# Two units' score rows spread together, from separate halves of TensorE's rows, in a two-layer graph attention kernel

## The chip, the cores and the metric

The kernel runs on all 8 NeuronCores of one Trainium2 chip, two of the 16 graphs on each core, with no traffic between cores. The metric is the device time of the slowest core, in microseconds (us).

## What is computed

Two graph attention layers, each with a residual and a layer norm, on x of 16 x 1024 x 512 (float32) and an adjacency of 16 x 1024 x 1024. The part that the change touches is the second layer:

```python
h = jnp.einsum('bnf,hfo->bhno', x, W)          # 8 heads of 64
s1 = jnp.einsum('bhno,ho->bhn', h, a1)
s2 = jnp.einsum('bhno,ho->bhn', h, a2)
e = jax.nn.leaky_relu(s1[..., :, None] + s2[..., None, :], negative_slope=0.2)
attn = jax.nn.softmax(jnp.where(adj > 0, e, NEG_INF), axis=-1)
h_prime = jnp.einsum('bhnm,bhmo->bhno', attn, h)
x = _layernorm(x + h_prime_with_heads_side_by_side)
```

The exponential of the leaky ReLU takes one of two product forms, by the sign of s1 + s2. So the kernel sums the neighbours' rows once with all edges (`all1`) and once with those edges alone for which s1 > -s2 (`sums1`); both sums together give the softmax numerator and, in a 65th column of ones, its denominator.

## The kernel before

Each engine has one instruction stream, cut into stages (`project1`, `spread`, `gates`, ...). The order of the stages on each engine is written out by hand in the table `ORDER`; `run` walks through it. Engines meet through semaphores alone. TensorE works in order, so a stage that waits holds up all behind it.

Layer 0 fills the first third of the span, then `project1` multiplies the normed rows by layer 1's weights, with `split_x1` (transposes of x, and a split into a high and a low fp32r part) ahead of each. Then comes the long part: 2 graphs x 16 units, a unit being one head and one half (512) of the target nodes. A unit m of these 32 is worked on as follows.

- `spread` (TensorE, `spread_scores`, L1227 to L1238): a row of the 512 scores s1 of this head is copied to all 128 partitions, by one matmul of the head's selector `pick` (128x128, ones in the two rows of that head) with `s_rows` (128x512, fp32r). It goes to PSUM bank `ps_b[m % 2]`.
- `gates` (VectorE, L1031): 8 instructions of 128x512 compare that bank with -s2 and multiply with the adjacency, and write `gate[m % 2]` (SBUF). The first of a unit waits for its spread and for the sums of unit m-2; the last raises `gate_ready`.
- `sums1` (TensorE, L1279): 4 groups of 8 matmuls, gate (128x128 as weights) with 260 columns of `xs`. They wait for `gate_ready`. Their banks are `ps_four[2:4]` and `ps_y`.
- `all1` (TensorE, L1255): 2 such groups per unit with the adjacency as weights, into the one bank `ps_ax`; ScalarE empties it (L819) before the next group may start (`ax_ready`).
- `evict1`, `all1`, `divide1` (ScalarE), `combine1`, `add1`, `weigh1`, `split_xw` (GpSimd, the latter two with ScalarE) scale, add up and divide.

The score rows come about once for each graph. `lay1` (VectorE) writes s1 of 8 tiles into `s_cols` twice, at columns 0 and 32 of each tile's 48. `rows1` on TensorE (L1225) transposes four tiles into one bank, ScalarE's `rows1` (L765) copies the bank rounded to fp32r, and VectorE's `rows1_low` (L997) overwrites the 8 rows from partition 32 with the rest that the rounding lost. With `pick`'s two ones per head the matmul adds high and low part. `pick` comes from `pick_raw`, which GpSimd fills after it has waited for the weights of layer 0 (L540 to L545).

```python
ps_b = [ps_four[:, i, :] for i in range(2)]
ps_rows = [ps_ax, ps_xt_flat]
```

`top1`, `turn_top1`, `spread_top1` and `factors` make the maximum over s2 per head and what is scaled by it; for graph 1 they and `rows1` use the bank `ps_xt_flat`, which is otherwise free in the long part, except for the last unit's last two sums.

Of the kernel before, what the change touches and what calls it, by code (L numbers as in the profile page):

```python
# [15 lines left out]
P = 128  # L16
# [3 lines left out]

ORDER = {
# [75 lines left out]
def streams(B, T, H):  # L97
# [57 lines left out]
        "rows1_low": [(b, half) for b in range(B) for half in range(2)],  # L155
# [14 lines left out]
        "spread": units,  # L170
# [4 lines left out]
def program(nc, xT, x, adjT, W_r, a_rows, W_rows, v_rows, out, x1_d):  # L175
# [14 lines left out]
    SC = 48  # L190
# [4 lines left out]
    with ExitStack() as ctx:  # L195
# [17 lines left out]
        ident = sb("ident", [P, P], F32)  # L213
        a_bc = sb("a_bc", [P, d], F32)
# [55 lines left out]
        pick_raw = x_res[:, T + 2:T + 4, :].rearrange("p a (h m) -> p (a h) m", m=P)  # L270
# [20 lines left out]
        ps_b = [ps_four[:, i, :] for i in range(2)]  # L291
# [17 lines left out]
        pick_raw_ready = sem("pick_raw_ready")  # L309
# [48 lines left out]
        s_rows_hi_ready = sem("s_rows_hi_ready")  # L358
# [85 lines left out]

        def products(n):
            return n % 2 if n < T else 1 + (n + 1) % 2
# [15 lines left out]
        def _(sp):  # L462
# [19 lines left out]
            def load_rows(b, k):  # L482
                m = b * T + k
                if m == 0:
                    sp.wait_ge(pick_ready, 1)
                if m >= ROWS:
                    sp.wait_ge(x1_stored[m % ROWS], 16 * (m // ROWS))
                sp.dma_start(rows[m % ROWS], x[b, k * P:(k + 1) * P, :]).then_inc(rows_loaded[m % ROWS], 16)
# [39 lines left out]
        def _(pool):  # L528
# [11 lines left out]
            pool.wait_ge(w0_ready, KC)  # L540
            pool.memset(pick_raw, 0.0).then_inc(pick_raw_ready, 1)
            for i in range(2):
                pool.wait_ge(pick_raw_ready, i + 1)
                pool.affine_select(out=pick_raw, in_=pick_raw, compare_op=ALU.not_equal, fill=1.0, base=-32 * i,
                                   pattern=[[-1, H], [0, P]], channel_multiplier=1).then_inc(pick_raw_ready, 1)  # L545
# [66 lines left out]

            def weigh1(b, h):
# [36 lines left out]
            def add1(b, n):  # L650
# [3 lines left out]
                if h == 0:  # L654
# [7 lines left out]
            run("gpsimd", {"leaky": leaky, "weigh0": weigh0, "narrow": narrow, "elu": add_elu,  # L662
                 "scale0": lambda b, g: scale_of_norm(b * TH + g),
                 "scale1": lambda b, g: scale_of_norm((B + b) * TH + g),
                 "ones": ones, "products1": products1, "weigh1": weigh1, "split_xw": split_xw, "factors": factors, "combine1": combine1, "add1": add1})

        @block.scalar
        def _(act):
# [650 lines left out]
```

## Time and profile before

| | us |
|---|---|
| median of 3 runs (lowest, highest) | 385.06 (384.49, 386.21) |
| the profiled execution | 382.76 |
| its span, first to last instruction, slowest core (core 6) | 380.6 |
| spans of the 8 cores | 378.0 to 380.6 |
| TensorE busy | 363.2 (95%) |
| VectorE busy | 319.7 (84%) |
| ScalarE busy | 257.9 (68%) |
| GpSimd busy | 297.6 (78%) |

Times of instructions are on core 6. PE is TensorE's matmuls, PEld its weight loads, DVE VectorE, ACT ScalarE, POOL GpSimd. A matmul's duration in the profile includes a modelled way through the array, and matmuls overlap, so its cost in a stream is read from start to start. Where a row merges several matmuls, the next row's start less its own is what they took.

### The profile page before, as it was taken

The numbers are of one execution on the slowest core, as the hardware profiler recorded it, in microseconds if no ns is written. First come the engines' busy times: TensorE is split into PE (matmuls) and PEld (weight loads), VectorE is DVE, ScalarE is ACT, GpSimd is POOL, SyncE is SP. The second block draws the span as 40 slices with busy tenths as digits, with TensorE's granted clock in tenths as the row PEclk, the third lists the DMA queues.
The fourth block names the chain that finished last, engine by engine and source line by source line (L and its number), as shares of the span: only waits on it lengthen the run. The fifth ranks groups of instructions, "written<-read, shape, count | busy, mean of one in ns | idle before, by whom it ended". The sixth has DMA issues, their size and how long they took to land.

```text
span 380.6 us, 7829 instructions; the slowest of 8 cores (378.0 to 380.6 us)
## 1 busy us (share of the span) xinstructions
PE 363.2 (95%) x2775; PEld 350.0 (92%) x2775; DVE 319.7 (84%) x594; ACT 257.9 (68%) x716; POOL 297.6 (78%) x283
## 2 busy tenths in 40 slices
PE   7998999999999998999999999999999999999980
PEld 5787779999999998999999999999999999999980
DVE  2376778997878786699999998999999999998974
ACT  4353452259355563663678789699999888978994
POOL 1525478587677997989699799998999999988772
PEclk9999999999999999999999999999999999999997
DMA  8879745526386445230000000000000520000005
GB/s 202 232 227 228 237 150 167 126 98 220 127 198 219 151 142 164 83 84 0 3 3 2 0 2 0 3 3 0 3 2 28 143 54 29 29 28 29 1 29 193
DMA packets 16454, 34.61 MB, mean 91 GB/s; under 512 B 1952, under 2 KB 1952, under 8 KB 16416
## 3 DMA queue, kind: packets, MB, share of 16 engines
q1 hardware_dynamic: 14112, 25.73, 22.3%
q10 hardware_dynamic: 2304, 8.39, 8.0%
q8 instruction: 22, 0.36, 0.4%
q14 instruction: 16, 0.13, 0.1%
HBM read 25.72 MB, written 8.39 MB: 90 GB/s over the span
## 4 chain that ended last, share of the span: by engine, by line
PE 77%; DVE 12%; DMA 5%; issue 2%; ACT 2%; POOL 1%; ACTq 0%; SPq 0%; DVEq 0%; POOLq 0%
PE ps_four L1279 14%; PE ps_pair L1255 14%; PE ps_y L1279 13%; PE ps_y L1182 9%; DVE gate L1031 7%; PE ps_pair L1182 4%; DMA hh<-adjT 4%; PE ps_four L1155 2%; PE ps_y L1206 2%; PE ps_y L1213 2%; PE ps_y L1212 2%; PE ps_y L1214 2%; PE ps_y L1207 2%; PE ps_y L1208 2%; PE ps_four L1157 2%; PE ps_four L1156 2%
## 5 line engine op out<-in xcount | busy, mean ns | idle before, releaser
L1031 DVE SCALAR_TENSOR_TENSOR gate<-ps_four,fac,at 128x512 fp32r<-128x512 f32 x256 | 171.6, 741 | 6.4 <-PE ps_y L1279 6.0
L1255 PE MATMUL ps_pair<-xs,at 128*128 128x260 f32 x512 | 73.6, 286 | 0.0
L1279 PE MATMUL ps_four<-xs,gate 128*128 128x260 f32 x512 | 68.5, 283 | 0.2 <-DVE gate L1031 0.2
L1255 PEld LDWEIGHTS ps_pair<-xs,at 128*128 128x128 f32 x512 | 67.0, 188 | 0.7
L1279 PE MATMUL ps_y<-xs,gate 128*128 128x260 f32 x496 | 67.5, 282 | 0.0
L1279 PEld LDWEIGHTS ps_four<-xs,gate 128*128 128x128 f32 x512 | 64.6, 188 | 0.6 <-DVE gate L1031 0.5
L1279 PEld LDWEIGHTS ps_y<-xs,gate 128*128 128x128 f32 x496 | 63.8, 188 | 0.6
L819 ACT ACTIVATE ax<-ps_pair,fac 128x130 f32<-128x130 f32 x128 | 40.5, 374 | 18.2 <-PE ps_pair L1255 17.7
L646 POOL TENSOR_TENSOR ev<-ev,ax 128x520 f32<-128x520 f32 (+1 forms) x32 | 37.9, 1185 | 7.6 <-ACT ax L819 3.3
L629 POOL TENSOR_TENSOR xs<-xw,xs 128x1040 fp32r<-128x1040 f32 x16 | 36.0, 2249 | 3.7 <-ACT xs L804 3.7
L643 POOL TENSOR_TENSOR ev<-ev 128x520 f32<-128x520 f32 (+1 forms) x32 | 35.0, 1093 | 0.9 <-ACT ev L842 0.9
L858 ACT ACTIVATE ev<-ev,rden 128x64 f32<-128x64 f32 x124 | 33.2, 357 | 1.4 <-DVE rden L1074 1.2
L563 POOL TENSOR_TENSOR xw<-wh,frp 128x520 f32<-128x520 f32 x16 | 19.9, 1251 | 17.7 <-DVE xs_sum L916 9.6
L733 ACT ACTIVATE x_res<-x_res,nbias,rstd 128x512 f32<-128x512 f32 x31 | 24.1, 811 | 14.2 <-DVE nbias L962 14.0
L555 POOL TENSOR_TENSOR rows_in<-wh,a_bc 128x512 f32<-128x512 f32 x16 | 21.6, 1365 | 13.8 <-DVE frp L889 12.2
L839 ACT ACTIVATE ev<-ps_four,fac 128x130 f32<-128x130 f32 x64 | 22.2, 375 | 7.3 <-PE ps_four L1279 5.8
L610 POOL TENSOR_TENSOR ev<-hh,ev 128x1024 f32<-128x1024 f32 x12 | 26.3, 2208 | 1.0 <-ACT hh L756 0.7
L623 POOL TENSOR_TENSOR xw<-hh,p 128x780 f32<-128x780 f32 x16 | 24.5, 1531 | 2.6 <-ACT p L770 2.2
L660 POOL TENSOR_TENSOR x_res<-x_res,ev 128x256 f32<-128x256 f32 (+1 forms) x32 | 23.2, 730 | 3.7 <-ACT ev L858 3.7
L576 POOL TENSOR_TENSOR x_res<-x_res,rows_in 128x512 f32<-128x512 f32 x16 | 20.5, 1298 | 6.8 <-DMA x_res<-x 5.4
L684 ACT ACTIVATE xT_hi<-hh 128x512 fp32r<-128x512 f32 x16 | 10.0, 631 | 21.0 <-PE ps_four L1157 10.4
L1155 PE MATMUL ps_four<-w,xT_hi 128*128 128x512 f32 x56 | 22.4, 399 | 1.7 <-DVE xT_lo L876 1.7
(159 smaller groups left out, 846.9 us busy)
## 6 DMA issues: line engine op xcount, KB each, us to landing
hh<-adjT ACTq DMA_DIRECT2D x16, 512.0 KB, 5.0
x_res<-x_scratch SPq DMA_DIRECT2D x24, 256.0 KB, 4.1
hh<-xT SPq DMA_DIRECT2D x16, 256.0 KB, 6.0
x_res<-x SPq DMA_DIRECT2D x16, 256.0 KB, 3.1
x_scratch<-x_res SPq DMA_DIRECT2D x16, 256.0 KB, 2.5
out<-x_res SPq DMA_DIRECT2D x16, 256.0 KB, 2.5
x_res<-W_r SPq DMA_DIRECT2D x4, 256.0 KB, 6.1
x_res<-W_rows SPq DMA_DIRECT2D x4, 256.0 KB, 6.6
```

What stands on the lines that cost most here:

```text
L610: pool.tensor_tensor(prod[products(n)].rearrange("p (v h o) -> p v h o", v=2, h=H), hh[b][:, j, :, 0:d].unsqueeze(1).broadcast_to([P, 2, H ...
L623: pool.tensor_tensor(xw[:, 0:S, :, :], hh[b][:, 0:S, h, :].unsqueeze(2).broadcast_to([P, S, 2, C]), p12[b][:, 0:S, :, h].unsqueeze(3).broa ...
L629: pool.tensor_tensor(xs[:, n % Q, :, 1:4:2, :], xw[:, :, :, :], xs[:, n % Q, :, 0:4:2, :].bitcast(F32), ALU.subtract).then_inc(xs_ready, 1)
L643: pool.tensor_tensor(e[:, :, 0:2, :], e[:, :, 0:2, :], e[:, :, 2:4, :], ALU.add).then_inc(ev2_ready, 1)
L646: pool.tensor_tensor(e[:, :, 0:2, :], e[:, :, 0:2, :], ax[n // 2 % 2][:, 0:tiles(m), head, :, :], ALU.add).then_inc(ax_added, 1)
L819: ins = act.activation(ax[j % 2][:, i, e, :, :], ps_ax[:, e * 2 * C:(e + 1) * 2 * C].rearrange("p (a c) -> p a c", a=2), ACT.Copy, scale=f ...
L858: ins = act.activation(e[:, i, 3, 0:d], e[:, i, 2, 0:d], ACT.Copy, scale=rden[m % EV][:, i:i + 1])
L1031: ins = dve.scalar_tensor_tensor(out=gate[m % 2][:, u, :], in0=ps_b[m % 2], scalar=fac[b][:, 0, u, h:h + 1], in1=at32[:, u, half * NH:(hal ...
L1155: pe.matmul(y, hi[:, k, :], w0_hi[:, k, :], start=(k == 0), stop=False)
L1182: mm = pe.matmul(ps_sum[s % 3][:, 0:Q * C], at0[b][:, j, c * P:(c + 1) * P], xs0[:, j, part, g * Q:(g + 1) * Q, :], start=(j == 0 and part ...
L1255: mm = pe.matmul(ps_ax[:, 0:4 * C], at32[:, u, c * P:(c + 1) * P], xs[:, s:s + 2, u, 2:4, :].rearrange("p s a c -> p s (a c)"), start=(u = ...
L1279: mm = pe.matmul(gated_sum(M)[:, 0:4 * C], gate[m % 2][:, u, i * P:(i + 1) * P], xs[:, (b * H + h) % Q, u, :, :].rearrange("p a c -> p (a ...
```

## The change

One `spread` stage now does two units, m and m+1. The selector and the score rows are read in two halves: unit m from partitions 0 to 63, unit m+1 from partitions 64 to 127. So there are two matmuls with 64 rows each, side by side, into two different banks of now three; the third is `ps_xt_flat`. `ORDER` has 16 `spread` entries where it had 32.

The split in high and low is moved ahead of the transposes. `lay1` writes the rounded scores at columns 0 and 64 (ScalarE) and what the rounding lost at columns 32 and 96 (GpSimd), now 40 columns per tile. `rows1_low` is gone from VectorE. `pick` is one copy of a 128x8 table that VectorE sums up from the identity at the start; GpSimd's three instructions for `pick_raw` are gone. As `ps_xt_flat` is now in the ring, TensorE waits before the maximum's transpose of graph 1 for the gates of unit 5 and before the score rows of graph 1 for the gates of unit 11. The order of the stages was written anew around this.

```diff
-        "spread": units,
+        "spread": [(b, n) for b in range(B) for n in range(0, U, 2)],
-    SC = 48
+    SC = 40
-        ps_b = [ps_four[:, i, :] for i in range(2)]
+        ps_b = [ps_four[:, 0, :], ps_four[:, 1, :], ps_xt_flat]
...
+    by_tile = [s_cols[:, o:o + T * SC].rearrange("p (t c) -> p t c", t=T) for o in (0, P // 2)]
...
 # GpSimd
-            pool.wait_ge(w0_ready, KC)
-            pool.memset(pick_raw, 0.0).then_inc(pick_raw_ready, 1)
-            for i in range(2):
-                pool.wait_ge(pick_raw_ready, i + 1)
-                pool.affine_select(out=pick_raw, ...)
+            def lay1(b, _):
+                for i, cols in enumerate(by_tile):
+                    pool.wait_ge(hi_laid, b * len(by_tile) + i + 1)
+                    pool.tensor_tensor(cols[:, :, 32:32 + H], s_both[b][:, :, 0:H], cols[:, :, 0:H], ALU.subtract
+                                       ).then_inc(laid_ready, 1)
 # ScalarE
+            def lay1(b, _):
+                act.wait_ge(s_ready, (b + 1) * T)
+                if b > 0:
+                    act.wait_ge(s_turned, 2 * b)
+                for cols in by_tile:
+                    act.activation(cols[:, :, 0:H].bitcast(F32R), s_both[b][:, :, 0:H], ACT.Copy).then_inc(hi_laid, 1)
-                act.activation(s_rows[b][:, half, :], ps_rows[b], ACT.Copy).then_inc(s_rows_hi_ready, 1)
+                act.activation(s_rows[b][:, half, :], ps_rows[b], ACT.Copy).then_inc(s_rows_ready, 1)
 # VectorE
+            dve.tensor_reduce(head_one[:, :], ident[:, :].rearrange("p (a c) -> p c a", c=32)[:, 0:H, :], AX.X, ALU.add)
-            def lay1(b, _): ...
-            def rows1_low(b, half): ...
 # gates
-                    ... in0=ps_b[m % 2] ...
+                    ... in0=ps_b[m % 3] ...
 # TensorE
             def rows1(b, half):
+                if b > 0:
+                    pe.wait_ge(gate_ready, LAST_BEFORE_ROWS + 1)
             def spread_scores(b, n):
-                h, half, _ = unit(b, n)
                 m = b * U + n
...
+                pe.wait_ge(s_rows_ready, max(2 * b + unit(b, n)[1] + 1, turned(m)))
+                if m > LAST_BEFORE_TOP + 2:
+                    pe.wait_ge(s2_sh_ready, 2)
                 if m - 1 > 0:
                     pe.wait_ge(gate_ready, m - 1)
-                pe.matmul(ps_b[m % 2], pick[:, h, :], s_rows[b][:, half, :], start=True, stop=True).then_inc(spread, 1)
+                for i in range(2):
+                    h, half, _ = unit(b, n + i)
+                    rows_of = slice(i * P // 2, (i + 1) * P // 2)
+                    pe.matmul(ps_b[(m + i) % 3], pick[rows_of, h, :], s_rows[b][rows_of, half, :], start=True, stop=True).then_inc(spread, 1)
```

Around the start of the long part TensorE's order changes as follows (`A` is a group of `all1`, `S3#0` the first group of `sums1` of unit 3):

```
before: project1#9  rows1#0 project1#10 split spread#0 spread#1 split project1#11 .. rows1#1 ..
after:  project1#9  spread_top1 project1#10 rows1#0 split split project1#11 spread(0,1) split ..
before: S0#0 A S0#1 A S0#2 A spread#2 spread#3 S0#3 S1#0 ..
after:  S0#0 spread(2,3) A S0#1 A S0#2 S0#3 S1#0 A S1#1 A S1#2 A S1#3 A S2#0 spread(4,5) ..
```

Places in TensorE's order where just one group of `sums1` stands between two of `all1`: 7 before, 15 after. Of the eight new ones five lie in units 0 to 13, two in units 17 and 19, one in unit 27.

## Rows read from the trace of the kernel before

**Rows 1.** The page's head and its first part.
```profile
span 380.6 us, 7829 instructions; the slowest of 8 cores (378.0 to 380.6 us)
PE 363.2 (95%) x2775; PEld 350.0 (92%) x2775; DVE 319.7 (84%) x594; ACT 257.9 (68%) x716; POOL 297.6 (78%) x283
```
**Rows 2.** Busy time by stretch: PE, PEld, DVE, ACT, POOL, clock, DMA share, GB/s.
```profile
175.00:268.00 93.00, 93.00 (x755) 92.10 (x755) 87.16 (x147) 75.36 (x251) 83.49 (x75) 1.00 0.01 1
268.00:300.00 32.00, 31.75 (x258) 31.33 (x258) 31.83 (x57) 29.85 (x92) 29.39 (x29) 1.00 0.12 33
300.00:368.00 68.00, 68.00 (x556) 67.52 (x555) 63.43 (x115) 58.91 (x199) 59.77 (x64) 1.00 0.11 37
```
**Rows 3.** TensorE's groups, shapes apart.
```profile
L1255 PE MATMUL ps_pair<-xs,at 128*128 128x260 f32 x512 | 73.6, 286 | 0.0
...
L1238 PE MATMUL ps_four<-s_rows,pick 128*128 128x512 f32 x32 | 12.1, 397 | 0.0
```
**Rows 4.** TensorE in order of time, around units 7 and 8: start, us, what.
```profile
217.95 1.12 PE L1279 MATMUL ps_y<-xs,gate 128*128 128x260 f32 x8
218.91 0.63 PE L1238 MATMUL ps_four<-s_rows,pick 128*128 128x512 f32 x2
219.38 1.13 PE L1255 MATMUL ps_pair<-xs,at 128*128 128x260 f32 x8
...
226.11 0.60 PE L1225 MATMUL ps_pair<-ident,s_cols 128*128 128x128 f32 x4
226.47 1.22 PE L1255 MATMUL ps_pair<-xs,at 128*128 128x260 f32 x8
227.52 0.64 PE L1279 MATMUL ps_four<-xs,gate 128*128 128x260 f32 x4
```
**Rows 5.** TensorE in order of time, within `project0`.
```profile
21.91 0.39 PE L1155 MATMUL ps_four<-w,xT_hi 128*128 128x512 f32 x1
22.14 0.39 PE L1156 MATMUL ps_four<-w,xT_hi 128*128 128x512 f32 x1
```
**Rows 6.** TensorE in order of time, `rows1#0` and the `project1` behind it.
```profile
154.73 0.60 PE L1225 MATMUL ps_pair<-ident,s_cols 128*128 128x128 f32 x4
155.08 0.36 PE L1206 MATMUL ps_y<-w,xT_hi 128*128 128x256 f32 x1
155.28 0.28 PE L1207 MATMUL ps_y<-w,xT_hi 128*128 128x256 f32 x1
155.40 0.28 PE L1208 MATMUL ps_y<-w,xT_lo 128*128 128x256 f32 x1
```
**Rows 7.** TensorE in order of time, first groups of the long part.
```profile
175.06 1.12 PE L1279 MATMUL ps_four<-xs,gate 128*128 128x260 f32 x8
176.02 1.13 PE L1255 MATMUL ps_pair<-xs,at 128*128 128x260 f32 x8
176.98 1.11 PE L1279 MATMUL ps_four<-xs,gate 128*128 128x260 f32 x8
177.96 1.21 PE L1255 MATMUL ps_pair<-xs,at 128*128 128x260 f32 x8
179.01 1.12 PE L1279 MATMUL ps_y<-xs,gate 128*128 128x260 f32 x8
```
**Rows 8.** VectorE in order of time; in brackets its idle time before.
```profile
164.93 2.06 DVE L1031 SCALAR_TENSOR_TENSOR gate<-ps_four,fac,at 128x512 fp32r<-128x512 f32 x3
...
267.59 5.36 DVE L1031 SCALAR_TENSOR_TENSOR gate<-ps_four,fac,at 128x512 fp32r<-128x512 f32 x8 [0.35 <-PE ps_y L1279]
...
328.22 5.36 DVE L1031 SCALAR_TENSOR_TENSOR gate<-ps_four,fac,at 128x512 fp32r<-128x512 f32 x8 [0.61 <-PE ps_y L1279]
```
**Rows 9.** The chain of waits, around 299 us.
```profile
298.88 0.75 DVE gate L1031
299.62 0.04 issue
299.67 2.20 PE ps_four L1279 x16
```
**Rows 10.** The instructions of `rows1_low`: duration min/median/max, first and last start.
```profile
L997 DVE TENSOR_TENSOR s_rows<-ps_pair,s_rows x4: 683/683/684, 156.8 to 266.6; 8x512 fp32r<-8x512 f32 x4
```
**Rows 11.** GpSimd in order of time, at the start.
```profile
12.03 2.33 POOL L544 TENSOR_SCALAR_AFFINE_SELECT x_res<-x_res 128x1024 f32<-128x1024 f32 x2
...
15.80 2.35 POOL L555 TENSOR_TENSOR rows_in<-wh,a_bc 128x512 f32<-128x512 f32 x2 [1.44 <-ACT wh L693]
```

More of the change, by code:

```diff
@@ L18 @@
 EPS = 1e-5
+LAST_BEFORE_TOP = 5
+LAST_BEFORE_ROWS = 11
 ORDER = {
@@ L154, in streams @@
         "lay1": batches,
-        "rows1_low": [(b, half) for b in range(B) for half in range(2)],
         "gates": [(0, (0, 0, 2)), (0, (0, 2, 5)), (0, (0, 5, 8)), (0, (1, 0, 3)), (0, (1, 3, 6)), (0, (1, 6, 8)), (0, (2, 0, 4)), (0, (2, 4, 8)), (0, (3, 0, 4)), (0, (3, 4, 8)), (0, (4, 0, 4)), (0, (4, 4, 8)), (0, (5, 0, 4)), (0, (5, 4, 8)), (0, (6, 0, 4)), (0, (6, 4, 8)), (0, (7, 0, 4)), (0, (7, 4, 8)), (0, (8, 0, 4)), (0, (8, 4, 8)), (0, (9, 0, 4)), (0, (9, 4, 8)), (0, (10, 0, 4)), (0, (10, 4, 8)), (0, (11, 0, 4)), (0, (11, 4, 8)), (0, (12, 0, 4)), (0, (12, 4, 8)), (0, (13, 0, 4)), (0, (13, 4, 8)), (0, (14, 0, 4)), (0, (14, 4, 8)), (0, (15, 0, 4)), (0, (15, 4, 8)), (1, (0, 0, 4)), (1, (0, 4, 8)), (1, (1, 0, 4)), (1, (1, 4, 8)), (1, (2, 0, 4)), (1, (2, 4, 8)), (1, (3, 0, 4)), (1, (3, 4, 8)), (1, (4, 0, 4)), (1, (4, 4, 8)), (1, (5, 0, 4)), (1, (5, 4, 8)), (1, (6, 0, 4)), (1, (6, 4, 8)), (1, (7, 0, 4)), (1, (7, 4, 8)), (1, (8, 0, 4)), (1, (8, 4, 8)), (1, (9, 0, 4)), (1, (9, 4, 8)), (1, (10, 0, 4)), (1, (10, 4, 8)), (1, (11, 0, 4)), (1, (11, 4, 8)), (1, (12, 0, 2)), (1, (12, 2, 4)), (1, (12, 4, 6)), (1, (12, 6, 8)), (1, (13, 0, 2)), (1, (13, 2, 4)), (1, (13, 4, 6)), (1, (13, 6, 8)), (1, (14, 0, 2)), (1, (14, 2, 4)), (1, (14, 4, 6)), (1, (14, 6, 8)), (1, (15, 0, 2)), (1, (15, 2, 4)), (1, (15, 4, 6)), (1, (15, 6, 8))],
@@ L213, in program @@
         ident = sb("ident", [P, P], F32)
+        head_one = sb("head_one", [P, H], F32)
         a_bc = sb("a_bc", [P, d], F32)
@@ L269, in program @@
         w1_raw = x_res[:, 0:KC, :]
-        pick_raw = x_res[:, T + 2:T + 4, :].rearrange("p a (h m) -> p (a h) m", m=P)
         hp = [x_res[:, 0:T, :].rearrange("p h (t d) -> p h t d", t=T), hp1[:, :, :, :]]
@@ L308, in program @@
         ident_ready = sem("ident_ready")
-        pick_raw_ready = sem("pick_raw_ready")
+        head_ready = sem("head_ready")
         pick_ready = sem("pick_ready")
@@ L357, in program @@
         s_turned = sem("s_turned")
-        s_rows_hi_ready = sem("s_rows_hi_ready")
+        hi_laid = sem("hi_laid")
         s_rows_ready = sem("s_rows_ready")
@@ L443, in evictions, with turned @@
             return 2 * m + 2 if m < B * U - 2 else B * U + m - 1
+        by_tile = [s_cols[:, o:o + T * SC].rearrange("p (t c) -> p t c", t=T) for o in (0, P // 2)]
+        def turned(m):
+            return 2 * B if m > LAST_BEFORE_ROWS + 2 else 0
         def products(n):
@@ L484, in load_rows @@
                 if m == 0:
+                    sp.wait_ge(w0_ready, KC)
                     sp.wait_ge(pick_ready, 1)
@@ L538, in _ @@
             pool.memset(top_diag[:, :], 0.0).then_inc(const_ready, 1)
-            pool.wait_ge(w0_ready, KC)
-            pool.memset(pick_raw, 0.0).then_inc(pick_raw_ready, 1)
-            for i in range(2):
-                pool.wait_ge(pick_raw_ready, i + 1)
-                pool.affine_select(out=pick_raw, in_=pick_raw, compare_op=ALU.not_equal, fill=1.0, base=-32 * i,
-                                   pattern=[[-1, H], [0, P]], channel_multiplier=1).then_inc(pick_raw_ready, 1)
             pool.wait_ge(const_ready, 6)
@@ L664, in _ @@
                  "scale1": lambda b, g: scale_of_norm((B + b) * TH + g),
-                 "ones": ones, "products1": products1, "weigh1": weigh1, "split_xw": split_xw, "factors": factors, "combine1": combine1, "add1": add1})
+                 "ones": ones, "lay1": lay1, "products1": products1, "weigh1": weigh1, "split_xw": split_xw, "factors": factors, "combine1": combine1, "add1": add1})
         @block.scalar
@@ L700, in pick_heads @@
             def pick_heads(_, __):
-                act.wait_ge(pick_raw_ready, 3)
-                act.activation(pick[:, :, :], pick_raw, ACT.Copy).then_inc(pick_ready, 1)
+                act.wait_ge(head_ready, 1)
+                act.activation(pick[:, :, :], head_one[:, :].unsqueeze(2).broadcast_to([P, H, P]), ACT.Copy).then_inc(pick_ready, 1)
             def weigh_start(b, _):
@@ L863, in _ @@
                  "weigh0": weigh0, "elu": elu, "norm0": norm0, "norm1": norm1, "split_x1": split_x1, "scores1": scores1,
-                 "rows1": rows1, "factors": factors, "at_conv": at_conv, "moments1": moments1, "weigh1": weigh1, "split_xw": split_xw, "all1": all1,
+                 "lay1": lay1, "rows1": rows1, "factors": factors, "at_conv": at_conv, "moments1": moments1, "weigh1": weigh1, "split_xw": split_xw, "all1": all1,
                  "evict1": evict1, "divide1": divide1})
@@ L868, in _ @@
         def _(dve):
+            dve.wait_ge(ident_ready, 2)
+            dve.tensor_reduce(head_one[:, :], ident[:, :].rearrange("p (a c) -> p c a", c=32)[:, 0:H, :], AX.X, ALU.add
+                              ).then_inc(head_ready, 1)
             def load_w0(_, k):
@@ L974, in split_x1 @@
                                   ).then_inc(xT_lo_ready, 1)
-            by_tile = s_cols[:, 0:T * SC].rearrange("p (t c) -> p t c", t=T)
             s1_cols = [s_both[b][:, :, 0:H] for b in range(B)]
@@ L984, in sums_of_products1 @@
                                   ).then_inc(s_ready, 1)
-            def lay1(b, _):
-                dve.wait_ge(s_ready, (b + 1) * T)
-                if b > 0:
-                    dve.wait_ge(s_turned, 2 * b)
-                dve.tensor_scalar(by_tile[:, :, 0:H], s1_cols[b], 1.0, None, ALU.mult).then_inc(laid_ready, 1)
-                dve.tensor_scalar(by_tile[:, :, 32:32 + H], s1_cols[b], 1.0, None, ALU.mult).then_inc(laid_ready, 1)
-            def rows1_low(b, half):
-                m = 2 * b + half
-                dve.wait_ge(s_rows_hi_ready, m + 1)
-                low = slice(32, 32 + H)
-                dve.tensor_tensor(s_rows[b][low, half, :], ps_rows[b][low, :],
-                                  s_rows[b][low, half, :].bitcast(F32), ALU.subtract).then_inc(s_rows_ready, 1)
             def top1(b, _):
@@ L1030, in gates @@
                 for u in range(first, end):
-                    ins = dve.scalar_tensor_tensor(out=gate[m % 2][:, u, :], in0=ps_b[m % 2], scalar=fac[b][:, 0, u, h:h + 1],
+                    ins = dve.scalar_tensor_tensor(out=gate[m % 2][:, u, :], in0=ps_b[m % 3], scalar=fac[b][:, 0, u, h:h + 1],
                                                    in1=at32[:, u, half * NH:(half + 1) * NH].bitcast(F32),
@@ L1109, in _ @@
                  "weigh0": weigh0, "divide0": divide0, "low0": low0, "elu": elu, "stats0": stats0, "split_x1": split_x1,
-                 "rows1_low": rows1_low, "top1": top1, "lay1": lay1, "factors": factors, "gates": gates,
+                 "top1": top1, "factors": factors, "gates": gates,
                  "gated1": gated1, "finish1": finish1, "total1": total1, "stats1": stats1, "norm_last": norm_last, "most1": most1, "rest1": rest1,
@@ L1165, in turn_top @@
                     pe.wait_ge(xT_lo_ready, 2 * B * T)
+                    pe.wait_ge(gate_ready, LAST_BEFORE_TOP + 1)
                 pe.transpose(ps_top[n][:, 0:P], top_in[:, :], ident[:, :]).then_inc(top_turned, 1)
@@ L1219, in rows1 @@
                     pe.wait_ge(s2_sh_ready, b + 1)
-                    pe.wait_ge(laid_ready, 2 * (b + 1))
+                    pe.wait_ge(laid_ready, len(by_tile) * (b + 1))
                 if half == 1:
                     pe.wait_ge(s_rows_ready, 2 * b + half)
+                if b > 0:
+                    pe.wait_ge(gate_ready, LAST_BEFORE_ROWS + 1)
                 for i in range(TH):
@@ L1228, in spread_scores @@
             def spread_scores(b, n):
-                h, half, _ = unit(b, n)
                 m = b * U + n
-                if m < 2:
+                if m == 0:
                     pe.wait_ge(pick_ready, 1)
-                pe.wait_ge(s_rows_ready, 2 * b + half + 1)
-                if m == 0:
                     pe.wait_ge(elu_ready, B * T)
+                if m == 2:
+                    pe.wait_ge(xT_lo_ready, 2 * B * T)
+                pe.wait_ge(s_rows_ready, max(2 * b + unit(b, n)[1] + 1, turned(m)))
+                if m > LAST_BEFORE_TOP + 2:
+                    pe.wait_ge(s2_sh_ready, 2)
                 if m - 1 > 0:
                     pe.wait_ge(gate_ready, m - 1)
-                pe.matmul(ps_b[m % 2], pick[:, h, :], s_rows[b][:, half, :], start=True, stop=True).then_inc(spread, 1)
+                for i in range(2):
+                    h, half, _ = unit(b, n + i)
+                    rows_of = slice(i * P // 2, (i + 1) * P // 2)
+                    pe.matmul(ps_b[(m + i) % 3], pick[rows_of, h, :], s_rows[b][rows_of, half, :], start=True, stop=True).then_inc(spread, 1)
             def all1(b, k):
```

91 rows, old and new, of the table ORDER are left out of this document.

## The prediction, made before the changed kernel was run

> **What bounds the kernel now.** I began with the page's head: TensorE is busy for 95% of the span [rows 1]. The stretches say more: from 175 to 368 us, the part that the change aims at, it is busy for 192.75 of 193 us [rows 2]. As the modelled durations of matmuls overlap, that could hide short stalls, so I added up the starts. A group of 8 matmuls of 260 columns takes 0.96 us where nothing hinders it (217.95 to 218.91), two spreads take 0.47 us, four transposes with what follows 0.36 us [rows 4]. Over the long part: 128 groups of sums at 0.96 = 122.9, 64 groups with the adjacency at 0.97 = 62.1 (512 matmuls [rows 3]), 30 spreads at 0.235 = 7.1, two sets of transposes 0.7: together 192.8 us, between the first group at 175.06 [rows 7] and the end of the last near 368. There is nothing left over: each 0.1 us that TensorE is spared here, and not made to wait for elsewhere, is 0.1 us of the time.
>
> VectorE is the next in line. Eight gates take about 5.3 us, a unit of TensorE 6.0 us, so it mostly waits. But from 267.59 us, where it waited for TensorE, to 328.22, where it does again, it has no such wait [rows 8]; from 268 to 300 us it is busy for 31.83 of 32 us [rows 2]; and at 299.67 the chain of waits goes from its last gate of a unit to TensorE's sums [rows 9]. In these 32 us both engines are full and VectorE has the last word. What TensorE is spared there is lost.
>
> **The change, part by part.**
>
> Spreads. 32 matmuls of 512 columns stand in 16 places [rows 3], and two side by side take 0.47 us today [rows 4]. No matmul with 64 rows, and no two that run at once, is in the trace, so the cost c of a new pair is bounded by rows. Below: the two stream together, c = 0.235 us, one spread. Then a pair saves 0.235. The same 512 columns take 0.23 us in project0 [rows 5], so the lower end can't be lower. Above: they run one behind the other, 0.47, and each change between full and half rows costs what the one change of mode in the trace does: the first matmul behind transposes takes 0.20 us until the next starts, where 0.12 is usual, so 0.08 more [rows 6]. Twice that makes c = 0.63, a loss of 0.16 a pair. I take a value between: that the pair streams together, but the second one's weights are loaded once the first has started. A load must fit between two starts; the four transposes follow each other at 0.09 us [rows 6], the closest two loads in these rows. c = 0.235 + 0.09 = 0.325, round 0.33. A pair saves 0.14.
>
> Where it counts: of the 16 pairs some three stand in the stretch that VectorE bounds. 13 x 0.14 = 1.8 us, against 13 x 0.235 = 3.1 at the lower bound and 13 x -0.16 = -2.1 at the upper (with all 16 then, -2.6, as a loss isn't hidden there).
>
> The Trainium skill bears on both ends. TensorE: Matmul & The Clock Gate (Part 3, on packing small matmuls) says that matmuls in different row groups run concurrently, with starts about 4 ns apart; no run here shows it yet, and by it c would be at my lower bound.
>
> The rewritten order. In 15 places instead of 7 just one group of sums stands between two of all1. The bank ps_ax must be emptied in between, and the second such group takes 1.05 us (177.96 to 179.01) where the first took 0.96 [rows 7]: 0.08 more. Of the eight new places two lie in VectorE's stretch (units 17 and 19); six count: +0.5 us. If ScalarE is late by more, it is more; if the planner's new order spreads other waits better, nothing. I keep 0 to 1.2.
>
> VectorE's relief. rows1_low is four instructions of 0.683 us [rows 10], 2.7 us, and lay1's small copies go too. Two of the four stand before the long part and two ahead of a wait for TensorE at 267.59 [rows 8], so they are idle time given back and move no end: 0. It is worth something only if VectorE is late elsewhere. The stretch from 268 to 300 us holds none of them.
>
> lay1. Two small copies on ScalarE and two subtractions on GpSimd for each graph, of 128x64, must be done before rows1. For graph 1 they lie many units ahead: 0. For graph 0 GpSimd has to reach them after a product; the new order runs rows1#0 one project1 (24 x 0.12 = 2.9 us) later, so TensorE doesn't wait: 0. But the first spread comes those 2.9 us later too, and gates of unit 0 with it. Before, unit 0's gates ended near 167 us and TensorE took them at 175.06 [rows 7, 8]: 8 us of cover, of which later gates and the split_x1 and sums of products put ahead of them use some 5 to 6. Unit 1's gates have about 1 us of cover left. I put it at 0, with up to 1 us of loss.
>
> Ring and waits. The pair waits for the gates of unit m-2, as spread m did; unit m+1's bank is the third. Spread m+1 now comes earlier, so no gate waits for it. The waits of the maximum (gates of unit 5) and of the score rows (unit 11) stand behind sums that need the same gates; behind them on TensorE are sums and all1, which would stall if it were not so. 0. Only the chain transposes, ScalarE's copy, second transposes, copy, spread(14,15) has to fit into about one unit of sums (6 us); the two copies are about 0.6 us each. 0.
>
> pick. GpSimd loses 3.3 us of filling. Its next work waits for ScalarE at 15.80, 1.44 us after that filling had ended [rows 11]: 0. VectorE's added sum stands in front of its first work, while the first loads are still on their way: 0. SP's order differs by one load moved ahead of two others: 0.
>
> Sum: -1.8 + 0.5 = -1.3 us. The profiled execution took 382.76 us, of which 380.6 are the span [rows 1]; so its time becomes 381.5. The median of the runs, 385.06, lies 2.3 above it, and I carry that over: 383.8 us, -0.3%. About 0.5% (1.9 us) is what a measurement of this kernel can tell from no change, so this is "within".
>
> **Rivals.**
>
> 1. Fully side by side, weights hidden too. c = 0.235: -3.1 + 0.5 = -2.6, 382.5 us; 382.0 if the order costs nothing. For it: the weight loads run ahead of the matmuls today without a visible gap (they are busy for 92.10 of the 93 us up to 268 [rows 2]). Against: two loads ahead are needed at once. Chance 0.32.
>
> 2. The change doesn't do what it says: the halves run one behind the other at 0.47, no switch cost. 385.06 + 0.5 = 385.6 us. For it: nothing in the trace shows two matmuls together. Chance 0.14.
>
> 3. The other side: changing between full and half rows empties the array, twice per pair. It decides once c passes 0.47 + (1.9 - 0.5)/16 = 0.56 us. A full drain would be what a matmul lasts beyond its streaming: a 512-column one 0.39 with 0.23 from start to start [rows 5], so 0.16. Twice that on a concurrent pair is 0.325 + 0.32 = 0.65 us: 16 x 0.18 + 0.5 = +3.4, 388.5 us. For it: the 0.08 after transposes [rows 6]. Against: going into the transposes costs nothing. Chance 0.18. The Trainium skill's page TensorEngine Tiling (Array Packing), under Key Properties, states that a change of tiling mode drains TensorE; the trace has no such change to agree with.
>
> 4. VectorE or GpSimd late at the start of the long part or near the ps_ax waits, by 2 us or more, over any gain: about 386 to 387.5 us. Against: idle VectorE near every unit. Chance 0.06.
>
> My forecast, a pair between 0.28 and 0.42 us with the order's cost: 0.30; its own range is 383.0 to 384.8.
>
> **How the numbers follow.** Faster by over 0.5% (below 383.1): nearly all of rival 1 and a little of the forecast, 0.36. Slower by over 0.5% (above 387.0): rival 3 and part of 4, 0.21. Within: 0.43. Range for 8 in 10: from the lower bound without the order's cost and with a little of the stretch that VectorE bounds, 381.7, up into rival 3 as far as 388.0.
>
> **What the new profile would show.** The pair's cost: start of the matmul behind a pair less start of its first, 0.33 by my sum, 0.24, 0.47 or 0.65 by the rivals; and the gap between the two starts of a pair, about 0.09, near 0, or 0.23. The matmul behind a pair starting late with its weight load late would be a drain. Groups of all1 at 1.05 in 15 places. TensorE waiting for gates still between 290 and 300 us, for the same reason as now. The first group of sums at about 175. I am wrong if c is outside 0.28 to 0.42, if VectorE's stretch gives way (then 3 more pairs count), or if TensorE waits for unit 1's or 2's gates.

## The result, and the profile after

The changed kernel takes 388.46 us (median of 4 runs, 387.88 to 389.10); the kernel before takes 384.77 us in the runs beside it. The ratio is 1.0083, with a 95% interval of 1.0046 to 1.0121: slower by 0.8%. Every median and ratio here and below is taken over fast runs alone: in some executions of any of these kernels the cores of a die show a lower clock and the time is some per cent longer.

The page's head and first part for the changed kernel, to be held against [rows 1]:

```profile
span 386.7 us, 7811 instructions; the slowest of 8 cores (381.5 to 386.7 us)
PE 368.8 (95%) x2775; PEld 349.6 (90%) x2775; DVE 318.4 (82%) x587; ACT 259.5 (67%) x720; POOL 295.0 (76%) x284
```

VectorE and GpSimd do less than before, and TensorE still sets the pace. Spans scatter from core to core before the long part, so I measure on one stretch: from the first to the last start of a matmul of `sums1` into `ps_four`. That row for the kernel before and then for the changed one (number of matmuls, duration in ns as min/median/max, first and last start in us):

```profile
L1279 PE MATMUL ps_four<-xs,gate x512: 277/282/387, 175.1 to 367.7; 128*128 128x260 f32 x171
```
```profile
L1291 PE MATMUL ps_four<-xs,gate x512: 277/282/389, 178.3 to 374.2; 128*128 128x260 f32 x171
```

192.6 us became 195.9. On the other cores it is 192.4 to 193.2 before and 195.9 or 196.0 after, so 3.4 us of the 3.7 that the kernel lost are in this stretch, alike on all cores. The later first start, 178.3 here, is not: it is 173.0 to 178.3 over the cores, and 172.7 to 177.2 in e5 below, which is the kernel before up to that point.

Now one pair, TensorE in order of time around 194 us in the changed kernel, matmuls first and then weight loads (`64*128` marks those with 64 rows):

```profile
193.24 0.64 PE L1291 MATMUL ps_four<-xs,gate 128*128 128x260 f32 x4
193.82 0.50 PE L1250 MATMUL ps_four<-s_rows,pick 64*128 64x512 f32 x1
193.82 0.50 PE L1250 MATMUL ps_pair<-s_rows,pick 64*128 64x512 f32 x1
194.25 1.22 PE L1291 MATMUL ps_four<-xs,gate 128*128 128x260 f32 x8
195.31 0.88 PE L1291 MATMUL ps_y<-xs,gate 128*128 128x260 f32 x6
```
```profile
193.81 0.18 PEld L1250 LDWEIGHTS ps_four<-s_rows,pick 64*128 64x128 f32 x1
193.82 0.18 PEld L1250 LDWEIGHTS ps_pair<-s_rows,pick 64*128 64x128 f32 x1
194.25 1.01 PEld L1291 LDWEIGHTS ps_four<-xs,gate 128*128 128x128 f32 x8 [0.24 <-issue]
195.19 0.91 PEld L1291 LDWEIGHTS ps_y<-xs,gate 128*128 128x128 f32 x7
```

The two halves do start together, at 193.82, and so do their weight loads. But neither load came ahead of its matmul, nor did the first full-row one behind them (194.25 and 194.25), as a load within the stream does (195.19 for the matmul at 195.31). The four matmuls before them take 0.58 us (193.24 to 193.82) where 0.48 is usual, the pair holds the array for 0.43, and the next eight take 1.06 (194.25 to 195.31) where 0.96 is usual [rows 4]. The other fourteen pairs of the stretch look alike: 0.42 to 0.44 us each, with both groups around them longer by 0.08 to 0.11. So a pair costs 0.10 + 0.43 + 0.10 = 0.63 us. Two full-row spreads cost 0.47 [rows 4].

The other loss is a wait of TensorE that the stretch did not have. The row of the waits (us in total, times, longest), and with it VectorE and then GpSimd in order of time (changed kernel, around 321 us):

```profile
PE ps_four L1291 <- DVE gate L1034: 0.9, 1, 0.9
```
```profile
316.20 5.34 DVE L1034 SCALAR_TENSOR_TENSOR gate<-ps_pair,fac,at 128x512 fp32r<-128x512 f32 x8
321.45 0.17 DVE L1077 RECIPROCAL rden<-ev 128x4 f32<-128x4 f32 x1
321.54 1.89 DVE L980 SCALAR_TENSOR_TENSOR nbias<-mv,rstd 128x2 f32<-128x2 f32 x1
```
```profile
321.16 2.25 POOL L636 TENSOR_TENSOR xs<-xw,xs 128x1040 fp32r<-128x1040 f32 x1
```

An instruction on 128x2 elements (`shift1`) takes 1.89 us: it starts just behind GpSimd's `split_xw` and ends with it. In the kernel before, the same instruction started 0.05 us ahead of `split_xw` and took 0.13 us:

```profile
316.53 0.13 DVE L962 SCALAR_TENSOR_TENSOR nbias<-mv,rstd 128x2 f32<-128x2 f32 x1
```
```profile
316.58 2.25 POOL L629 TENSOR_TENSOR xs<-xw,xs 128x1040 fp32r<-128x1040 f32 x1
```

The gates behind it come later for it, and TensorE, which in the kernel before waited 0.2 us for gates (at 299.67 [rows 9]), waits 0.9 us at 328.8.

### The profile page after: what moved, and what is told of

Read it like the earlier page. It is cut to its first block, busy times and chain, and to the rows that moved or that the text cites. A ratio compares the mean times of both kernels' runs of the same rounds, so it can differ in the third digit from the quotient of the medians.

```text
span 386.7 us, 7811 instructions; the slowest of 8 cores (381.5 to 386.7 us)
## 1 busy us (share of the span) xinstructions
PE 368.8 (95%) x2775; PEld 349.6 (90%) x2775; DVE 318.4 (82%) x587; ACT 259.5 (67%) x720; POOL 295.0 (76%) x284
## 4 chain that ended last, share of the span: by engine, by line
PE 77%; DMA 9%; DVE 7%; ACT 2%; issue 2%; POOL 1%; SPq 0%; ACTq 0%; DVEq 0%; POOLq 0%
PE ps_pair L1267 16%; PE ps_four L1291 15%; PE ps_y L1291 15%; PE ps_y L1186 6%; DMA hh<-adjT 4%; PE ps_pair L1186 3%; DMA x_res<-x_scratch 3%; DVE gate L1034 3%; PE ps_four L1158 2%; PE ps_four L1160 2%; PE ps_four L1159 2%; PE ps_y L1210 2%; PE ps_y L1216 2%; PE ps_y L1212 2%; PE ps_y L1211 2%; PE ps_y L1217 2%
## 5 line engine op out<-in xcount | busy, mean ns | idle before, releaser
L1034 DVE SCALAR_TENSOR_TENSOR gate<-ps_four,fac,at 128x512 fp32r<-128x512 f32 x176 | 118.4, 740 | 7.1 <-PE ps_y L1291 6.3
L1267 PE MATMUL ps_pair<-xs,at 128*128 128x260 f32 x512 | 74.5, 288 | 0.0
L1291 PEld LDWEIGHTS ps_y<-xs,gate 128*128 128x128 f32 x496 | 62.4, 188 | 1.0 <-issue 1.0
L1034 DVE SCALAR_TENSOR_TENSOR gate<-ps_pair,fac,at 128x512 fp32r<-128x512 f32 x80 | 53.7, 742 | 4.4 <-PE ps_y L1291 3.5
```

Of the source, the lines that this page charges most:

```text
L1034: ins = dve.scalar_tensor_tensor(out=gate[m % 2][:, u, :], in0=ps_b[m % 3], scalar=fac[b][:, 0, u, h:h + 1], in1=at32[:, u, half * NH:(hal ...
L1267: mm = pe.matmul(ps_ax[:, 0:4 * C], at32[:, u, c * P:(c + 1) * P], xs[:, s:s + 2, u, 2:4, :].rearrange("p s a c -> p s (a c)"), start=(u = ...
L1291: mm = pe.matmul(gated_sum(M)[:, 0:4 * C], gate[m % 2][:, u, i * P:(i + 1) * P], xs[:, (b * H + h) % Q, u, :, :].rearrange("p a c -> p (a ...
```

## The experiments

All are on 8 cores. "Stretch" is the one above; before it is 192.5, changed 195.9.

### e1_full_rows: the changed kernel with full-row spreads

```diff
-                    rows_of = slice(i * P // 2, (i + 1) * P // 2)
-                    pe.matmul(ps_b[(m + i) % 3], pick[rows_of, h, :], s_rows[b][rows_of, half, :], ...)
+                    pe.matmul(ps_b[(m + i) % 3], pick[:, h, :], s_rows[b][:, half, :], ...)
-            dve.tensor_reduce(head_one[:, :], ident[:, :].rearrange(...)
+            dve.tensor_reduce(head_one[:, :], ident[:, 0:P // 2].rearrange(...)
```

> The changed kernel with everything kept (order, three banks, the split ahead of the transposes) but its 32 spread matmuls on all 128 rows again; the table for pick has its ones in the lower half alone, so each still picks one head. Theory 1, changing between full and half rows costs: a pair takes 0.63 us from the traces of the changed kernel and two full-row spreads take 0.47, so the stretch from the first to the last group of sums in ps_four (192.5 us before, 195.9 changed, on every core) becomes 195.9 - 15 x 0.16 = 193.5, and the time 388.5 - 2.6 = 385.9. Theory 2, the new order and its waits cost it: stretch stays at 195.9, time at 388.5. Full-row spreads 0.235 us from start to start.

Measured: 386.03 us, ratio to before 1.0035 (1.0006 to 1.0065). The stretch is 194.3 us (194.2 to 194.4 over the cores). TensorE in the chain of waits around a pair, and its row of waits (us in total, times, longest):

```profile
304.20 0.97 PE ps_pair L1266 x8
305.17 0.23 PE ps_four L1249
305.40 0.23 PE ps_pair L1249
305.64 0.98 PE ps_y L1290 x8
```
```profile
PE ps_four L1290 <- DVE gate L1034: 1.3, 2, 1.1
```

With full rows the two spreads cost 0.47 us again and the groups around them are back at 0.97. 1.6 of the 3.4 us are gone, not the 2.4 that 15 times 0.16 gave. The missing 0.7 us is TensorE waiting for VectorE's gates. The same two rows of TensorE, first in the changed kernel and then in e1:

```profile
303.34 1.22 PE L1267 MATMUL ps_pair<-xs,at 128*128 128x260 f32 x8
304.39 2.08 PE L1291 MATMUL ps_four<-xs,gate 128*128 128x260 f32 x16
```
```profile
299.70 1.20 PE L1266 MATMUL ps_pair<-xs,at 128*128 128x260 f32 x8
301.06 2.19 PE L1290 MATMUL ps_four<-xs,gate 128*128 128x260 f32 x16 [0.16 <-DVE gate L1034]
```

Counted from the stretch's first start, the first of these rows begins 1.57 us earlier in e1 (123.5 against 125.0), which is ten pairs at 0.16. But e1 then takes 1.36 us to the next row where the changed kernel takes 1.05, and 2.02 for that one where it takes 1.93 (to 303.08 and to 306.32): it has caught up with VectorE and gives 0.4 us back. In the same way it loses 0.1 near 312 and 0.2 at 325.6, where the wait behind `shift1` is longer by that much. The rest, 1.8 us against the kernel before, is not the rows.

### e2_same_half: both matmuls of a pair on the lower half

```diff
-                    rows_of = slice(i * P // 2, (i + 1) * P // 2)
+                    rows_of = slice(0, P // 2)
```

> The changed kernel, but both matmuls of a pair read the lower half of the rows, so they can't run side by side. Theory 1 (the two halves do run together in the changed kernel, the loss is the change of mode around them): the second one adds its whole streaming, 0.22 us: a pair takes 0.85, the stretch 195.9 + 15 x 0.22 = 199.2 us, the time 391.9. Theory 2 (they never ran together and 0.43 is two in a row): nothing changes, 388.5. The starts of the two would be 0.22 us apart instead of 0.00.

Measured: 391.44 us, ratio 1.0154 (1.0108 to 1.0201). The stretch's row, and TensorE in order of time around one pair:

```profile
L1291 PE MATMUL ps_four<-xs,gate x512: 277/282/388, 178.3 to 377.6; 128*128 128x260 f32 x171
```
```profile
193.01 1.11 PE L1291 MATMUL ps_four<-xs,gate 128*128 128x260 f32 x8
194.06 0.50 PE L1250 MATMUL ps_four<-s_rows,pick 64*128 64x512 f32 x1
194.40 0.39 PE L1250 MATMUL ps_pair<-s_rows,pick 64*128 64x512 f32 x1
194.72 1.22 PE L1291 MATMUL ps_four<-xs,gate 128*128 128x260 f32 x8
195.78 1.12 PE L1291 MATMUL ps_y<-xs,gate 128*128 128x260 f32 x8
```

The stretch is 199.3 us, 199.2 expected. The second matmul now starts 0.34 us behind the first (0.22 expected), and the pair holds the array for 0.66 us (194.06 to 194.72) instead of 0.43: 0.23 more, one streaming. So the halves of the changed kernel do run side by side, and what is saved by that is 0.23 us a pair.

### e3_before_half_rows: the kernel before, each spread on half the rows

```diff
-                pe.matmul(ps_b[m % 2], pick[:, h, :], s_rows[b][:, half, :], ...)
+                pe.matmul(ps_b[m % 2], pick[0:P // 2, h, :], s_rows[b][0:P // 2, half, :], ...)
```

> The kernel before with one edit: each of its 32 spreads reads the lower 64 rows alone (the high and low score rows both lie there), so each is a single half-row matmul among full-row ones. Theory 1 (two changes of mode cost 0.4 us whatever lies between them): each spread takes about 0.63 us where it took 0.235; where two stood side by side they share one pair of changes (4 such places in the long part, and the first). About 26 entries x 0.4 = +10 us in the long part, 202.5 instead of 192.5, and the time 385 + 10.5 = 395.5. Theory 3 (the cost is that of two matmuls at once: two weight loads, two banks written): a single half-row matmul costs as a full one, 385.

Measured: 394.57 us, ratio 1.0266 (1.0227 to 1.0306). The stretch's row and TensorE around a single spread:

```profile
L1279 PE MATMUL ps_four<-xs,gate x512: 277/282/389, 177.0 to 379.7; 128*128 128x260 f32 x171
```
```profile
194.59 1.11 PE L1279 MATMUL ps_y<-xs,gate 128*128 128x260 f32 x8
195.63 0.49 PE L1238 MATMUL ps_four<-s_rows,pick 64*128 64x512 f32 x1
196.05 1.24 PE L1255 MATMUL ps_pair<-xs,at 128*128 128x260 f32 x8
197.13 1.12 PE L1279 MATMUL ps_four<-xs,gate 128*128 128x260 f32 x8
```

202.7 us, 202.5 expected. One half-row matmul alone costs what the pair does: 1.04 for the group before (194.59 to 195.63), 0.42 for itself, 1.08 for the group behind, which is 0.08 + 0.42 + 0.11 = 0.61 us. The 30 spreads of the stretch stand in 27 places there, so the 10.2 us make 0.38 for each. No second matmul, no third bank, no new order is in this kernel: about 0.4 us is the price of going from full to half rows and back, whether one half-row matmul lies between, two side by side, or two in a row (e2).

### e4_full_rows_spaced and e5_before_spaced: groups of all1 set apart

e4 is e1, e5 the kernel before; in both some groups of `all1` are moved behind one more group of sums on TensorE, so that of the close places (one group of sums between two of `all1`) 2 are left of 15 and 1 of 7. That takes 11 moves in e4 and 4 in e5, for example in e4:

```diff
-  ... all1 sums1 all1 sums1*3 ...
+  ... all1 sums1*2 all1 sums1*2 ...
```

> As e1_full_rows, and in 13 of the 15 places where one group of sums1 stands between two of all1, the second all1 is moved one group later in TensorE's order. Theory 1b (each such place costs 0.08 to 0.1 us, since the one bank ps_ax has to be emptied): stretch 13 x 0.09 = 1.2 us shorter than e1_full_rows less about three places in VectorE's stretch, so about 192.6; time 385.0. Rival: ScalarE's own order then holds things up and it is the same or longer.

> The kernel before with one edit to TensorE's order: in 6 of its 7 places where one group of sums1 stands between two of all1, the second all1 comes one group later. If such a place costs 0.08 us and nothing else moves, the stretch from the first to the last group of sums in ps_four is 192.0 instead of 192.5 us and the time the same within noise (384.6). Rival, from e4_full_rows_spaced where 13 such moves made ScalarE, whose own order was left, wait and then hold TensorE up: the stretch grows by 1 to 3 us.

Measured: e4 391.51 us (ratio 1.0182, 1.0146 to 1.0218), e5 387.64 us (1.0067, 1.0045 to 1.0089). The stretches are 197.7 to 198.5 and 194.7 to 195.1 us, so 4 and 2.3 us longer than without the moves. TensorE's waits in e4, then in e5:

```profile
PE ps_four L1291 <- DVE gate L1035: 2.3, 3, 1.1
PE ps_pair L1267 <- ACT ax L834: 1.6, 2, 0.8
PE ps_four L1291 <- ACT ev L857: 0.7, 1, 0.7
PE ps_y L1291 <- ACT ev L857: 0.6, 1, 0.6
```
```profile
PE ps_pair L1256 <- ACT ax L820: 1.6, 2, 0.8
PE ps_y L1280 <- ACT ev L843: 0.3, 1, 0.3
PE ps_four L1280 <- DVE gate L1032: 0.2, 1, 0.2
```

Both got longer, as the rival said, but mostly for another reason than the one that it gives. The moves left two groups of `all1` directly one behind the other in two places of each kernel, where the one bank `ps_ax` has to be emptied with no sums to fill the time. In e5:

```profile
181.05 1.13 PE L1256 MATMUL ps_pair<-xs,at 128*128 128x260 f32 x8
183.00 1.21 PE L1256 MATMUL ps_pair<-xs,at 128*128 128x260 f32 x8 [0.81 <-ACT ax L820]
```

The first takes 1.95 us to the next, where a close group takes 1.05. That happens twice in each kernel, 1.8 us of e5's 2.3 and of e4's 4. ScalarE's order, which was written for the old sequence, adds a wait in e5: at 218.35 TensorE waits 0.3 us for an eviction that ScalarE does only after the group of `all1` for which it had waited; with what the groups around it take longer, that is 0.6 us. The other two groups that were moved in e5 take 0.97 us instead of 1.05, 0.2 us together: 1.8 + 0.6 - 0.2 = 2.2 of the 2.3. So the 0.08 of a close pair does come back where a move brings nothing else.

### e6_full_rows_shift and e7_changed_shift: the small instruction moved

e6 is e1, e7 the changed kernel, both with this edit in VectorE's order:

```diff
- ... stats1 gates*2 total1 shift1 total1 ...
+ ... stats1 gates shift1 gates total1*2 ...
```

> As e1_full_rows, and in VectorE's order the third shift1 of the long part (a 128x2 instruction, L980) moved ahead by four gates and a reciprocal. In e1_full_rows it took 1.95 us at 318.23, until GpSimd's split_xw ended, and TensorE waited 1.1 us for gates at 325.6. Theory: in its new place no long GpSimd instruction is under way, it takes under 0.6 us, TensorE's wait at that place goes, the stretch becomes 194.3 - 1.0 = 193.3 us and the time 385.6. Rival: VectorE is simply full there, and TensorE's wait stays at about 1 us wherever the small instruction stands.

> The changed kernel with the same one move of shift1. Theory: TensorE's wait of 0.9 us for gates goes, the stretch becomes 195.9 - 0.9 = 195.0 us. Rival: it stays at 195.9.

Measured: e6 385.05 us, ratio 0.9999 (0.9973 to 1.0025); e7, one run, 386.14 us. The stretch of e6 is 193.1 to 193.3 us on five cores, 193.6 to 195.0 on the other three, where `shift1` took 1.06 us in this execution and TensorE waited up to 1.7 us for gates; that of e7 is 194.8 to 195.0 on all. VectorE in e6, then the rows of the stretch of e6 and of e7:

```profile
315.28 2.70 DVE L1034 SCALAR_TENSOR_TENSOR gate<-ps_pair,fac,at 128x512 fp32r<-128x512 f32 x4
317.91 0.56 DVE L980 SCALAR_TENSOR_TENSOR nbias<-mv,rstd 128x2 f32<-128x2 f32 x1
318.39 2.71 DVE L1034 SCALAR_TENSOR_TENSOR gate<-ps_pair,fac,at 128x512 fp32r<-128x512 f32 x4
```
```profile
L1290 PE MATMUL ps_four<-xs,gate x512: 277/282/387, 178.6 to 371.9; 128*128 128x260 f32 x171
```
```profile
L1291 PE MATMUL ps_four<-xs,gate x512: 277/282/389, 176.9 to 371.8; 128*128 128x260 f32 x171
```

Both as expected, 193.3 and 194.9: the instruction takes 0.56 us in its new place, and about 1.0 us of the stretch comes back, with full rows and with half rows. The edit also changes where four gates and a reciprocal stand, so it shows what the place of `shift1` costs and not the instruction's duration alone.

## Why the prediction was wrong, step by step

It said 383.8 us, "within", with a range to 388.0. The result is 388.46, slower by more than 0.5%. Its rival 3, the full drain around each pair, had 388.5 and a chance of 0.18.

**The step that failed** is the value chosen for c, the cost of a pair. The bounds were 0.235 and 0.63; I took 0.33, as "the pair streams together, but the second one's weights are loaded once the first has started". c is 0.63, the upper bound's number, though not for its reason. The halves stream together, so that the lower bound's half of the argument was right. The loads are not one behind the other either, they start 0.01 us apart. What I left out of the chosen value was the change of mode, though I had priced it for the upper bound: 2 x 0.08 from the first matmul behind transposes [rows 6]. Even put on top of 0.235 that would have been too little: 0.395. With 0.63 for c, the prediction's own sum is 385.06 + 16 x 0.16 + 0.5 = 388.1 us. It costs 0.4 by itself (e3), and in the traces of the changed kernel and of e3 neither the half-row loads nor the first full-row load behind them run ahead of their matmuls; that this is the reason for the 0.4 is argued, not shown.

The Trainium skill's sentence on this, in TensorEngine Tiling (Array Packing), Key Properties, is the one I gave to rival 3: changing the tiling mode drains TensorE. The trace now agrees; what the change costs here is 0.10 us lost ahead of the pair, 0.20 more than one streaming in the pair, 0.10 behind. The Trainium skill's TensorE: Matmul & The Clock Gate, Part 3, on starts a few ns apart, is borne out as well: both halves start at the same 193.82. Here the first rule outweighs the second: 0.23 saved by running together (e2), 0.4 paid for the changes.

**The closing sum of the stretch**, 3.4 us:

| | us | from |
|---|---|---|
| half-row pairs among full-row matmuls | 1.6 | e7 less e6, 194.9 - 193.3 |
| small instruction behind GpSimd | 1.0 | changed less e7, 195.9 - 194.9 |
| the rest of the new order | 0.8 | e6 less before, 193.3 - 192.5 |

The first line is less than the 15 x 0.16 = 2.4 us of the single pairs, though each pair does cost 0.16. The kernels with full rows, e1 and e6, are ahead of the changed one by 1.6 us near 300 us, and from there on wait 0.7 us more for gates than their counterparts with half rows (e1's rows above).

**The rewritten order**: +0.5 us was forecast, for closer groups of `all1`. In e6's trace 14 of the 15 close groups of `all1` take 1.04 to 1.06 us, and all 7 in that of before; 7 x 0.08 = 0.6 us of the 0.8 in the last line. The other 0.2 is a place where TensorE is late for gates in e6 and not before: its group of `all1` at 320.06 us takes 1.10 us instead of 0.97, the two groups of sums behind it 2.01 instead of 1.92, and VectorE's gate ends at 321.10, 0.06 ahead of the sums:

```profile
320.06 1.14 PE L1266 MATMUL ps_pair<-xs,at 128*128 128x260 f32 x8
321.16 2.18 PE L1290 MATMUL ps_four<-xs,gate 128*128 128x260 f32 x16
```

The forecast of the order lacked one more term: the order also placed `shift1` behind `split_xw`, which is the 1.0 us of the second line. I had looked for VectorE's lateness at the start of the long part and near the waits for `ps_ax`, at 2 us or more and with a chance of 0.06 (rival 4). The place and the size were wrong: in the changed kernel TensorE didn't wait for gates at the start. Its first wait for gates in the long part comes at 328 us.

**VectorE's stretch** around 300 us: I said that what TensorE is spared there is lost, and that TensorE would still wait for gates between 290 and 300 us. In the changed kernel it doesn't: the half-row pairs slow it down, and it comes there without a wait. But e1 puts the argument to the test and bears it out: spared 1.6 us by then, TensorE waits for gates until 301.06 and gives 0.4 us back, close to the three pairs (3 x 0.16) that I had left out of the count.

**A misreading**: the 32 spreads of the kernel before stand in 28 places, not 16; in the long part only three times two stand together. It did not change the sum, as a single full-row spread costs half of two.

**Right**: TensorE bounds the long part, so that the 3.4 us of the stretch are nearly the whole 3.7; VectorE's relief (rows1_low, lay1), GpSimd's lost filling and the third bank were put at nothing, and e6, which keeps all three, equals the kernel before within 0.3%; no run takes them one by one. That rival 3's total fits to 0.1 us is in part luck: it put 2.9 us on the pairs and 0.5 on the order, where 1.6 and 0.8 were measured, and knew nothing of the 1.0 us for `shift1`.

No version here beats the kernel before. The one nearest is e6, at 0.9999 (0.9973 to 1.0025).

## What to carry to other kernels

Matmuls on separate halves of the rows run together, but going to half rows and back costs about 0.4 us in a stream of full-row matmuls, nearly two streamings of 512 columns. A pair saves 0.235, so with the one pair at a time that three banks allow, it loses. By the same numbers two pairs in a row would save 0.47 and just pay for the change; that is an estimate, no run has it. And when a mechanism has a price at one end of the range, ask whether it is also part of the value in between: here the concurrency and the change of mode were both true.

A change that makes the bounding engine faster is paid in full only as far as the next engine has slack: 2.4 us of cheaper pairs became 1.6, as TensorE then waited for VectorE. When the order on one engine is changed in a tuned schedule, look at what each move puts side by side, and at the orders of the engines that follow: four groups moved on TensorE alone cost 2.3 us (e5), 1.8 of them in two places where two users of one bank came to stand together.

## What the runs showed of the hardware that was not expected

- One half-row matmul of 512 columns among full-row ones occupies TensorE for 0.61 us, two side by side for 0.63 us, a full-row one for 0.235 us. Two half-row matmuls on the same half, one behind the other, take 0.85 us (0.09 + 0.66 + 0.10).
- A VectorE instruction on 128x2 elements with two operands in SBUF (`nbias<-mv,rstd`) took 0.13 us in the kernel before when it started just ahead of a GpSimd instruction of 128x1040, and 1.89 us (2.03 in e1) when it started behind one. In the changed kernel and in e6, on all cores, each instance of it in the long part that started while a GpSimd instruction was under way ended within 0.03 us of the end of that one: 285.64 + 0.61 against 284.00 + 2.24 in the changed kernel, and 317.91 + 0.56 against 317.34 + 1.11 in e6, so the 0.56 of the new place is such a wait too, of a shorter instruction. The gates, which read one operand from PSUM, kept their 0.66 us each (5.34 for eight) beside other GpSimd instructions.
